# Graph layer: 28 instead of 26 quads of edges by counts and products, and the counting's compares shared between ScalarE and VectorE

**Profiler page.** The page is one execution under the profiler, slowest core; times in us unless marked ns, Lnnn a source line. Parts: engine busy times, 40 slices in busy tenths (PEclk is TensorE's granted clock), DMA queues, the critical chain, the costliest instruction groups (busy, mean ns, idle before and its releaser), DMA issues.

```text
span 1857.7 us, 25273 instructions
## 1 busy us (share of the span) xinstructions
PE 1248.4 (67%) x7515; PEld 1047.8 (56%) x7516; DVE 1451.4 (78%) x2820; ACT 1254.7 (68%) x2500; POOL 1380.8 (74%) x1468
## 2 busy tenths in 40 slices
PE   4868888666566666665567666566666666666676
PEld 3757666555455555555456555555555555554565
DVE  9678777554338888888888888888888898989852
ACT  3239999767337676667676676667776766777765
POOL 7677777777777777777777777777777777777764
PEclk9879999888877788878877888778777888888878
DMA  8743333223348888888888888888887889888862
GB/s 192 218 141 116 94 98 109 84 82 94 101 134 245 240 245 251 253 235 255 245 243 249 239 258 248 250 240 248 249 256 240 263 245 262 259 242 248 244 194 74
DMA packets 242152, 379.97 MB, mean 205 GB/s; under 512 B 43147, under 2 KB 115485, under 8 KB 242009
## 3 DMA queue, kind: packets, MB, share of 16 engines
q1 hardware_dynamic: 194757, 283.66, 49.9%
q0 software_dynamic: 46688, 94.40, 20.3%
q10 hardware_dynamic: 564, 0.23, 0.1%
HBM read 360.00 MB, written 18.13 MB: 204 GB/s over the span
## 4 chain that ended last, share of the span: by engine, by line
POOL 69%; issue 23%; DVE 3%; DMA 2%; PE 1%; ACTq 0%; ACT 0%; SPq 0%; DVEq 0%; POOLq 0%
POOL g L645 69%; DMA g<-tally_table 2%; DVE rows_b L907 1%; DVE g L1128 1%; DVE norms L891 1%; DMA g<-p_table,src_e 0%; PE z L1244 0%; PE bank L1363 0%; PE bank L1244 0%; PE z L1439 0%; PE bank L1392 0%; DMA p_table<-g 0%; PE z L1237 0%; ACTq L680 0%; DVE xs L1091 0%
## 5 line engine op out<-in xcount | busy, mean ns | idle before, releaser
L645 POOL DMA_INDIRECT g<-p_table,src_e x1419 | 1341.4, 945 | 444.9 <-issue 431.3
L1128 DVE SCALAR_TENSOR_TENSOR g<-z,norms,g 128x1024 bf16<-128x1024 f32 (+1 forms) x767 | 884.9, 1213 | 15.5 <-DMA g<-tally_table 14.4
L1363 PE MATMUL bank<-work,g 128*128 128x128 f32 x2918 | 501.5, 342 | 5.8 <-ACT g L783 5.7
L1363 PEld LDWEIGHTS bank<-work,g 128*128 128x128 f32 x2918 | 463.9, 250 | 61.3 <-issue 46.5
L1068 DVE TENSOR_TENSOR g<-z,g 128x1024 f32<-128x1024 f32 x183 | 222.9, 1218 | 279.2 <-DMA g<-p_table,src_e 271.8
L783 ACT ACTIVATE g<-g 128x1024 f32<-128x1024 f32 x183 | 192.8, 1054 | 351.3 <-DVE g L1068 351.0
L774 ACT ACTIVATE work<-columns,rel_e 128x128 f32<-128x128 f32 x1048 | 320.3, 391 | 0.0
L1370 PE MATMUL bank<-ident,count 128*1 128x128 f32 x436 | 90.2, 320 | 327.7 <-DVE acc L1078 327.5
L1350 PE MATMUL z<-work 128*128 128x128 f32 x1478 | 209.4, 302 | 65.8 <-DVE g L1068 33.0
L1350 PEld LDWEIGHTS z<-work 128*128 128x128 f32 x1478 | 201.5, 218 | 70.5 <-issue 61.0
L1370 PEld LDWEIGHTS bank<-ident,count 128*1 128x1 f32 x436 | 24.9, 85 | 363.8 <-DVE acc L1078 345.5
(11 more groups left out here) (143 smaller groups left out, 953.1 us busy)
## 6 DMA issues: line engine op xcount, KB each, us to landing
g<-tally_table SPq DMA_DIRECT2D x708, 256.0 KB, 4.4
rel_q<-rel_table SPq DMA_DIRECT2D x46, 512.0 KB
rows_b<-rel_table SPq DMA_DIRECT2D x46, 512.0 KB
g<-p_table,src_e POOLq DMA_INDIRECT x1419
g<-tally_table SPq DMA_DIRECT2D x59, 128.0 KB, 4.1
work<-q_table SPq DMA_DIRECT2D x97, 64.0 KB
w<-q_table SPq DMA_DIRECT2D x96, 64.0 KB
g<-p_table SPq DMA_DIRECT2D x12, 512.0 KB
```

Source lines behind the costliest of these rows:

```text
L645: nc.gpsimd.indirect_dma_start(out=g[:, slot(n), j * HID:(j + 1) * HID], out_offset=None, in_=p_table, in_offset=bass.IndirectOffsetOnAxis ...
L1128: nc.vector.scalar_tensor_tensor(product[i % BUFFERS][:, 0:w], turned[:, 0:w], minus_q[:, d:d + 1], tally_row[i % BUFFERS][:, 0:w], ALU.ma ...
L1363: last = nc.tensor.matmul(u_bank[k % 2][:, at:at + WIN], g[:, slot(n), HID * c:HID * (c + 1)], member[:, m % 2, 4 * (n % 2) + c, :], start ...
```

**Starting point.**

| | value |
|---|---|
| median of 3 runs | 1855.64 us (1853.85 to 1856.78) |
| profiled execution: its own time / its span | 1859.53 us / 1857.7 us |
| POOL (GpSimd) busy | 1380.8 us, 74% |
| DVE (VectorE) busy | 1451.4 us, 78% |
| ACT (ScalarE) busy | 1254.7 us, 68% |
| PE (TensorE) busy | 1248.4 us, 67% |
| chain that ended last | POOL 69%, issue 23%, DVE 3%, DMA 2% |

**Reference program.**

```python
h = relu(layernorm(x))                                  # 12500 x 64
e = concat([h[src], h[dst]], axis=1)                    # 200000 x 128
m = relu(e @ W1 + b1) @ W2 + b2                         # 200000 x 64
s = segment_sum(m, dst); cnt = segment_sum(1, dst)
out = x + s / maximum(cnt, 1)[:, None]
```

**Modification.** Q0 goes from 26 to 28, and the first kind of group ends at quad 128 in place of 126. By the formulas of the kernel, DENSE goes from 59 to 68, NC from 104 to 112, the groups of dense nodes (DGROUPS) from 12 to 14, the pairs from 212 to 236, the couples from 183 to 182. Six pairs a round are counted from round 3 in place of five (40 rounds), with 12 places in place of 10, and of six pairs VectorE makes the low one-hot of two, by one compare, and ScalarE that of four, by two passes each. The products are in rounds 49 to 174, with 68 in each span: ten rounds for each full span as before, six in place of five for the last. Some tiles move within their buffers. The function `gather` and the DMA loads are not changed in form.

```diff
--- before.py
+++ after.py
@@ -46,9 +46,9 @@
 
 
 
-Q0 = 26
+Q0 = 28
 COUPLES = -(-(QUADS - Q0) // 2)
-GROUP_SIZES = ((126, 4), (320, 2), (QT * 128, 1))
+GROUP_SIZES = ((128, 4), (320, 2), (QT * 128, 1))
 
 
 def groups():
@@ -141,7 +141,9 @@
            if near(n)[0] < PER_GROUP * (i + 1) and near(n)[-1] >= PER_GROUP * i]
 TALLY_FIRST = [min(p for p, (i, _) in enumerate(TALLIES) if i == k) for k in range(DGROUPS)]
 TALLY_LAST = [max(p for p, (i, _) in enumerate(TALLIES) if i == k) for k in range(DGROUPS)]
-ROUND_TALLIES, TALLY_ROUND, TALLY_PLACES = 5, 3, 10
+ROUND_TALLIES, TALLY_ROUND, TALLY_PLACES = 6, 3, 12
+
+VECTOR_TALLIES = (1, 4)
 
 
 def tallies(m):
@@ -160,12 +162,21 @@
 TAIL = NODES - SPAN * (SPANS - 1)
 BUFFERS = 6
 PRODUCT_ROUND = tally_round(len(TALLIES) - 1) + 7
-SPAN_ROUNDS = [10] * (SPANS - 1) + [5]
+SPAN_ROUNDS = [10] * (SPANS - 1) + [6]
 SPAN_FIRST = [PRODUCT_ROUND + sum(SPAN_ROUNDS[:k]) for k in range(SPANS)]
 PRODUCT_LAST = PRODUCT_ROUND + sum(SPAN_ROUNDS) - 1
 
 SPREAD_FROM = PRODUCT_ROUND
 MEMBER_FROM = PRODUCT_ROUND
+
+
+def on_vector(p):
+
+    return p % ROUND_TALLIES in VECTOR_TALLIES
+
+
+def on_scalar_to(p):
+    return sum(not on_vector(k) for k in range(p))
 
 
 def products_in(m):
@@ -288,20 +299,20 @@
 
         low_digits = slots[:, RING * 512:RING * 512 + 512]
         low_hot = [above_ring(512 + 256 * k, 256, BF16) for k in range(TALLY_PLACES)]
-        high_hot = [above_ring(3072 + 64 * k, 64, BF16)[:, 0:125] for k in range(TALLY_PLACES)]
-        tally_stage = above_ring(3712, 256, U16)[0:125, :]
-        q_dense = above_ring(3712, 128, F32)[0:DENSE, :]
+        high_hot = [above_ring(3584 + 64 * k, 64, BF16)[:, 0:125] for k in range(TALLY_PLACES)]
+        tally_stage = above_ring(4352, 256, U16)[0:125, :]
+        q_dense = above_ring(4352, 128, F32)[0:DENSE, :]
         tally_row = [above_ring(512 * k, 512, U16) for k in range(BUFFERS)]
         product = [above_ring(512 * k, 512, BF16) for k in range(BUFFERS)]
         p_rows = above_ring(3072, 1024, F32).rearrange("p (j h) -> p j h", h=HID)
 
         parts_d = norms[:, 0:SPANS * DENSE].rearrange("p (d k) -> p d k", k=SPANS)
         digit_i, digit, src_of_edge = (norms[:, NC * k:NC * (k + 1)] for k in range(3))
-        high_key, low_key = (norms[:, SPANS * DENSE + NC * k:SPANS * DENSE + NC * (k + 1)] for k in range(2))
-        added, by_count = (norms[:, SPANS * DENSE + DENSE * k:SPANS * DENSE + DENSE * (k + 1)] for k in range(2))
-        minus_q = norms[:, 1020:1020 + DENSE]
-        edges_d, of_node = norms[0:125, 1081:1081 + DGROUPS], norms[0:125, 1095:1095 + PER_GROUP]
-        assert 3 * NC <= SPANS * DENSE and SPANS * DENSE + 2 * NC <= 1020 and DENSE <= min(61, NC) and DGROUPS <= 14
+        high_key, low_key = (norms[:, NC * k:NC * (k + 1)] for k in (3, 4))
+        minus_q, added = (norms[:, SPANS * DENSE + DENSE * k:SPANS * DENSE + DENSE * (k + 1)] for k in range(2))
+        by_count, low_seen = minus_q, norms[:, 1086:1086 + TALLY_PLACES]
+        edges_d, of_node = norms[0:125, 1060:1060 + DGROUPS], norms[0:125, 1080:1080 + PER_GROUP]
+        assert 5 * NC <= SPANS * DENSE and (SPANS + 2) * DENSE <= 1060 and DENSE <= NC and DGROUPS <= 20 and TALLY_PLACES <= 14
 
         work = sb("work", [128, STAGES * UNIT_COLS + 512])
         q_stage = [work[0:NP, k * UNIT_COLS:(k + 1) * UNIT_COLS] for k in range(STAGES)]
@@ -793,11 +804,11 @@
                 if p >= TALLY_PLACES:
                     act.wait_ge(tallied, p - TALLY_PLACES + 1)
                 j = TALLIES[p][1]
-                nc.scalar.activation(low_hot[p % TALLY_PLACES], low_digits, ACT.Abs, bias=low_key[:, j:j + 1], scale=1.0)\
+                nc.scalar.activation(low_hot[p % TALLY_PLACES], low_digits, ACT.Abs, bias=low_key[:, j:j + 1], scale=-1.0)\
                     .then_inc(far_low_done, 1)
 
             def low_hot_of(p):
-                act.wait_ge(far_low_done, p + 1)
+                act.wait_ge(far_low_done, on_scalar_to(p + 1))
                 nc.scalar.activation(low_hot[p % TALLY_PLACES], low_hot[p % TALLY_PLACES], ACT.Relu, bias=1.0, scale=-1.0)\
                     .then_inc(low_hot_done, 1)
 
@@ -815,12 +826,12 @@
                 for i in range(DGROUPS):
                     if m == tally_round(TALLY_LAST[i]) + 2:
                         stage_tallies(i)
-                of = tallies(m)
+                of = [p for p in tallies(m) if not on_vector(p)]
                 for p in of[0:1]:
                     far_low_of(p)
-                for p in of:
-                    if p + 1 in of:
-                        far_low_of(p + 1)
+                for p, after in zip(of, of[1:] + [None]):
+                    if after:
+                        far_low_of(after)
                     low_hot_of(p)
 
             def fast():
@@ -1102,7 +1113,7 @@
                 dve.wait_ge(edge_keys, 3)
                 nc.vector.scalar_tensor_tensor(high_key, rel_e[:, 0:NC], float(HIGH_DIGITS), digit, ALU.mult, ALU.add)\
                     .then_inc(edge_keys, 1)
-                nc.vector.scalar_tensor_tensor(low_key, digit, 512.0, src_of_edge, ALU.mult, ALU.subtract)\
+                nc.vector.scalar_tensor_tensor(low_key, digit, -512.0, src_of_edge, ALU.mult, ALU.add)\
                     .then_inc(edge_keys, 1)
                 for k in range(4):
                     nc.vector.tensor_scalar(low_digits[:, 128 * k:128 * (k + 1)], columns[:, :], float(128 * k), None, ALU.add)\
@@ -1113,10 +1124,13 @@
             def high_hot_of(p):
 
                 if p == 0:
-                    dve.wait_ge(edge_keys, 5)
+                    dve.wait_ge(edge_keys, 10)
                 if p >= TALLY_PLACES:
                     dve.wait_ge(tallied, p - TALLY_PLACES + 1)
                 i, j = TALLIES[p]
+                if on_vector(p):
+                    nc.vector.tensor_scalar(low_hot[p % TALLY_PLACES], low_digits, low_key[:, j:j + 1], 0.0,
+                                            ALU.is_equal, ALU.add, accum_out=low_seen[:, p % TALLY_PLACES:p % TALLY_PLACES + 1])
                 nc.vector.tensor_scalar(high_hot[p % TALLY_PLACES], columns_p[:, 0:125], high_key[:, j:j + 1],
                                         float(-PER_GROUP * HIGH_DIGITS * i), ALU.subtract, ALU.is_equal).then_inc(high_hot_done, 1)
 
@@ -1397,7 +1411,8 @@
 
                 i, j = TALLIES[p]
                 pe.wait_ge(high_hot_done, p + 1)
-                pe.wait_ge(low_hot_done, p + 1)
+                if not on_vector(p):
+                    pe.wait_ge(low_hot_done, on_scalar_to(p + 1))
                 if p == TALLY_FIRST[i]:
                     if i >= 2:
                         pe.wait_ge(tally_staged, i - 1)
```

**After the run.** The kernel now needs 0.58% more time.

The changed kernel took 1866.48 us (median of 10 runs, 1864.07 to 1872.15) and the kernel before 1855.25 us (median of 10 runs, 1853.2 to 1861.37). The ratio is 1.0058, with a 95% interval of 1.0044 to 1.0072, so the change costs about 11 us where I had forecast a gain of 5.6 us.

What follows compares the result with a forecast made beforehand. From about 62 us on, GpSimd's issue of gathers was taken as the bound; 1855.6 - 10 (eight gathers fewer) + 4 (last span) = about 1850 us, range 1843 to 1867, chances 0.55 faster, 0.22 same, 0.23 slower.

Steps and rivals of the forecast that it cites:

- eight gathers fewer give back 10 us: On GpSimd's path, in whatever stage they fall: two quads fewer by gathers save 8 x 1.25 = 10 us.
- the added products nearly fill VectorE: VectorE in full spans: 1.08 us more a round against 1.20 us of slack, about 8.8 to 9.87 us of 9.99.
- GpSimd may run ahead by about a round, so single long rounds are absorbed.: GpSimd's lead in rounds with products: about a round, absorbing single long rounds but not a mean deficit.
- The other side that I named: Exposed transposes and late tally rows make VectorE's round 10.15 us: 126 x 0.16 = 20 us, about 1868 us; slower's chance 0.23.
- later landings cost nothing because gathers took the same time: Gathers: DMA share rises from 0.86 to 0.93 and lengthens landings, but gathers took the same time at 0.35.
- 4 us for the last span: Last span, six rounds of 11.3 short products, entered with VectorE late: waits for tally rows add 4 us.
- the transposes: VectorE at every new span: eight transposes of 0.30 us, hidden before; 1.2 us showing would be 0.1 us a round.
- the counting is safe: Tallies: ScalarE goes from five pairs of 1.35 us a round to four; VectorE, 76% busy, gains two short compares.

**Why the prediction was wrong.**

**The main cause.** The change made GpSimd, the engine that sets the pace, stand still for want of finished sums: 23.1 us in the changed kernel's trace, 4.9 us before. That is more than the 10 us that eight gathers fewer give back. With GpSimd's limit on its lead taken away alone, the changed kernel went from 1.0058 to 0.9964 of the time before; the same edit on the kernel before brought 0.9977.

**Where it stood still.** Two places. The larger single wait is near the end. TensorE stops once for the last product and the counts that follow, and GpSimd needs the sums behind this stop. Before the change the stop was 2.1 us of wait and 3.4 us of matmuls, and GpSimd stood for 4.01 us. After it the stop was 4.0 and 5.5 us, partly because TensorE's granted clock was 0.56 there and not 0.81, and as the stop had moved from round 176 to 174, the turns of one batch of means (matmuls that TensorE has ahead of the sums, 1.9 us) came behind it: GpSimd stood for 8.25 us. With all products one round later and nothing else, the stop was in front of a round that GpSimd does not test (it tests every second one), and the wait was gone. The ratio fell from 1.0058 (1.0044 to 1.0072) to 1.0003 (0.9993 to 1.0013), but only 3.6 us of the 7.3 between the two traces are waits, so the stop's own price is not shown by it. The other place is rounds 133 to 171 (some 13 us of waits in the trace, none before), where GpSimd may be only 8 quads ahead: the way from a round's last gather to its sums had to fit in 16 gathers, 20 us, and its median in rounds 147 to 168 went from 18.0 to 21.0 us; of the 11 tested rounds there, none was over 20 us before and 7 after. By their means the way grew by 3.3 us: 0.7 by later landings, 1.3 because VectorE was still at products when the rows had come, 1.3 behind the start of the add.

**Right, as a term: eight gathers fewer give back 10 us.** They stayed at 1.25 us each. What the kernel gets of it once the limit is out of both kernels is less clear: by the ratios the changed one is 0.13% faster, some 2 us (0.9964 against 0.9977, on two chips, intervals overlapping), by the two profiled spans 7.5 us (1847.2 against 1854.7).

**Half right: the added products nearly fill VectorE.** The added 1.08 us a round was as computed, as the time of one product did not change (1.277 us). Wrong was the slack against which I set it. I took 1.20 us a round as a mean over 600 to 1740 us; in rounds 140 to 170, where each round adds two groups of sums, it was 28.6 us in 30 rounds, 0.95 us. So the 0.12 us that I left to VectorE was a deficit of 0.13 us there. With the limit on GpSimd's lead taken away VectorE hardly waited, and a round took it 10.17 us, against the 9.99 of eight gathers.

**Wrong, and the step that failed: "GpSimd may run ahead by about a round, so single long rounds are absorbed."** I read the lead as a reserve. It was the constraint: the allowance of 20 us runs from a gather to the sums of its round, all products of the round lie on that way, and before the change 18.0 us of it were used up in rounds 147 to 168. Single long rounds were not absorbed: one way of 28.0 us cost 8.25 us at once. I had read that GpSimd hardly waited for TensorE (4.9 us) and took that for distance, though it says nothing of how near to a wait it was. Nor is it only VectorE's work in the late rounds: with the late products cut so that VectorE idled for 34.1 us in 30 rounds, GpSimd still waited 21.3 us in all.

**The other side that I named came near the time by luck.** It had VectorE's round at 10.15 us in all 126 rounds with products and the time at about 1868 us; measured were 1866.48. But the changed kernel was only 2.3 us late at round 140, its rounds from 60 to 140 took 10.00 us each, and the rest was lost in 30 rounds of 10.29 us and at TensorE's stop, by waits of GpSimd.

**Wrong in part: later landings cost nothing because gathers took the same time.** The time on GpSimd did stay (945 and 947 ns). The landing did not: from the last gather's end to the arrival of its rows it went from 3.6 to 4.2 us (means over rounds 60 to 167), and it lies on the way of 20 us. With half of each row of counts loaded the landing took 3.0 us and the ratio fell to 0.9995. The DMA share came to 0.89, not to the 0.93 that I estimated.

**Mis-sized: 4 us for the last span.** I put it on short products and late rows. In the trace GpSimd's waits from round 170 on went from 4.5 to 11.0 us, 6.5 more, and 4.2 of these are at TensorE's stop for the last product, which I did not look at.

**Mis-sized: the transposes.** I allowed 1.2 us for each new span; VectorE waited 4.2 us for them in all between 600 and 1740 us.

**Right: the counting is safe.** With only the counting part of the change the ratio was 0.9991 (0.9979 to 1.0002).

**What stays open.** The gains of the single edits do not add up: late products cut 0.45 points, rows halved 0.63, both at the load of before 0.55, the shift by one round 0.55, of a loss of 0.58. One wait removed lets another grow (with the shift, one of 6.4 us stood at round 157). Setting products and rows of counts both back brought the way to 18.0 us and yet left 8.0 of the 12.0 us of waits below round 170. The trace says where: of all its waits over 0.4 us, 14.8 us, 13.7 are for sums that TensorE makes behind the turns of a batch of means, at the last product's stop and in three rounds before it; in the kernel before, these four batches stood in odd rounds, which GpSimd does not test. No run moved the batches alone, so their share is read and not shown. The ratios compare chips: the changed kernel itself was not timed again beside the experiments, and differences of 0.2 points between them are within the intervals.

The Trainium skill, in "Perfetto Trace Analysis", section "Identifying the Most-Contended Engine", tells to find the engine with the highest occupancy and to optimize that first. In this trace that would be VectorE (87%), and taking work from it in rounds 49 to 138 did little (1.0038), while GpSimd at 74% set the pace and lost it in waits. Its section "Optimization Strategy" says that a kernel can have several regimes, and to look within one for the gaps and for the semaphore that each waits on. The trace agrees: the gap of 8.25 us on GpSimd led to TensorE's stop in round 174.

**What to carry to other kernels.**

Where a producer is held to a distance from its consumer, add up the whole way from issue to release, other work on the in-order engines included, and set it against the distance; a producer that does not wait may be 2 us from waiting. When a constant moves a one-off stop or other work to another iteration, look which iterations the waits test: with all products one round later, a wait of 8.25 us was gone. Read slack in each stage by itself: a mean of 1.20 us a round hid a stretch of 0.95.

**What the runs showed of the hardware.**

Gathers that GpSimd issues in the same 0.95 us landed after 3.0 us at a total traffic of 182 to 185 GB/s (half of each row of counts loaded), after 3.6 us at 247 to 252 (before) and after 4.2 us at 264 to 271 (after), as means over rounds 60 to 167. TensorE's 28 matmuls for the counts took 5.54 us at a granted clock of 0.56 in the changed kernel and 6.14 us at 0.50 with the products one round later; 24 of them took 3.36 us at 0.81 and 2.84 us at 1.00. VectorE's product took 1.278 us before and 1.277 us after, under both loads, and 1.120 us at 872 columns: transfers slowed transfers, not the engine. GpSimd's pitch differed a little between executions, 1.247 to 1.252 us, which over 1,400 gathers is 7 us, and that is why single profiles were not compared to the microsecond.
